# Clearing the routed rows' memory in four portions instead of six

**Trace summary.** One profiled execution on the slowest core, in us unless ns is written; L12 is line 12 of the kernel. 1 busy time (PEld: TensorE's weight loads), 2 busy tenths in 40 slices (PEclk: granted clock), 3 DMA queues, 4 the chain that ended last, 5 costly groups with the idle time before them and its releaser, 6 DMA issues. The chain is left out here.

```text
span 1865.7 us, 41267 instructions
## 1 busy us (share of the span) xinstructions
PE 1670.6 (90%) x15356; PEld 729.3 (39%) x15356; DVE 1477.0 (79%) x2202; ACT 1392.7 (75%) x2697; POOL 664.8 (36%) x1052
## 2 busy tenths in 40 slices
PE   3799998999999998998395899999999999998994
PEld 2222222222222236898282222222223222237893
DVE  4999988999999973544555999999999999935544
ACT  4499987998999996443234599999999999985441
POOL 4700033143244224575014600042433144243762
PEclk9899999999999999999697899999999999999997
DMA  3333324211011105675202211111111121025776
GB/s 118 114 104 124 129 88 147 71 56 49 25 49 38 26 17 153 196 254 164 90 1 84 94 37 26 30 41 34 43 42 28 26 58 46 9 67 177 237 234 202
DMA packets 105718, 164.50 MB, mean 88 GB/s; under 512 B 38144, under 2 KB 65280, under 8 KB 105520
## 3 DMA queue, kind: packets, MB, share of 16 engines
q1 hardware_dynamic: 96432, 143.14, 25.0%
q0 software_dynamic: 9088, 18.76, 2.8%
HBM read 98.35 MB, written 57.42 MB: 83 GB/s over the span
## 5 line engine op out<-in xcount | busy, mean ns | idle before, releaser
L1097 DVE TENSOR_REDUCE nmax<-ps 128x2 f32<-128x1024 f32 x1024 | 1177.0, 1218 | 76.6 <-PE ps L1671 75.7
L918 ACT ACTIVATE pbuf<-ps 128x512 f32<-128x512 f32 x2048 | 1107.3, 596 | 89.2 <-PE ps L1657 68.7
L1686 PE MATMUL ps<-pbuf,vst 128*32 128x256 f32 x8192 | 655.7, 392 | 25.9 <-ACT ct L895 25.9
L1671 PE MATMUL ps<-ks,qs 48*128 48x512 bf16 x2048 | 398.1, 386 | 32.7 <-DVE nmax L1097 24.4
L1657 PE MATMUL ps<-qs,ks 51*128 51x512 bf16 x2048 | 409.5, 388 | 8.1 <-DMA qs<-nm_scratch 5.9
L1686 PEld LDWEIGHTS ps<-pbuf,vst 128*32 128x32 f32 x8192 | 164.4, 108 | 390.1 <-issue 214.6
L1657 PEld LDWEIGHTS ps<-qs,ks 51*128 51x128 bf16 x2048 | 103.5, 92 | 433.2 <-ACT pbuf L918 378.1
L967 ACT ACTIVATE mh<-ps,wt 128x256 f32<-128x256 f32 x312 | 126.0, 471 | 140.9 <-PE ps L1794 140.9
L600 POOL CAST nm<-negm 128x16 bf16<-128x16 f32 x64 | 13.1, 205 | 503.3 <-DVE negm L1105 502.9
L743 POOL DMA_INDIRECT y_scratch<-ysb,goes x156 | 151.3, 970 | 82.5 <-DVE ysb L1452 46.6
L1806 PE MATMUL ps<-wt,mh 128*128 128x128 f32 x1248 | 151.8, 275 | 0.0
(11 more groups left out here) (240 smaller groups left out, 1146.1 us busy)
## 6 DMA issues: line engine op xcount, KB each, us to landing
wt<-in_w SPq DMA_DIRECT2D x78, 578.0 KB
rows_scratch<-wt SPq DMA_DIRECT2D x52, 417.5 KB, 4.6
part_scratch<-qkv SPq DMA_DIRECT2D x32, 384.0 KB, 2.6
ks<-part_scratch SPq DMA_DIRECT2D x384, 32.0 KB
qs<-part_scratch SPq DMA_DIRECT2D x384, 32.0 KB
xt<-rows_scratch SPq DMA_DIRECT2D x78, 130.0 KB
qkv<-y_scratch SPq DMA_DIRECT2D x16, 512.0 KB, 7.1
qkv<-ct SPq DMA_DIRECT2D x240, 16.0 KB
```

Of the source, the lines that this page charges most:

```text
L918: act.activation(pbuf[:, step % 3, u, :], ps[:, s_bank(i), :], ACT.Exp, scale=SCALE).then_inc(s_taken, 1)
L1097: dve.tensor_reduce(nmax[:, half, kh, 4 * j + 2 * u:4 * j + 2 * u + 2], ps[:, bank:bank + 2, :], AX.X, ALU.max, negate=True).then_inc(max_ ...
L1671: last = mm(ps[:, bank + hb, :], qs[G % 3][rows, pair, first:first + P], ks[G % 3][rows, pair, kh * 512:kh * 512 + 512], start=True, stop= ...
L1686: last = mm(ps[32 * u:32 * u + 32, PV_BANK, cut], vst[G % 2][:, s % 8, u, :], pbuf[:, (G * 16 + s) % 3, u, cut], start=(s % 8 == 0 and par ...
```

**Old kernel.**

| | before |
|---|---|
| device time, median of 3 runs | 1869.67 us (1868.51 to 1872.27) |
| profiled execution | 1867.51 us, its span 1865.7 us |
| mean granted TensorE clock | 0.967 of full |
| busy: PE / DVE / ACT / POOL | 1670.6 / 1477.0 / 1392.7 / 664.8 us |
| DMA moved | 164.50 MB, mean 88 GB/s |
| clears, issued by SyncE (L506) | 52 transfers of 417.5 KB, 118.8 to 328.5 us |
| first scatter of routed rows (L714) | 374.8 us |

**Reference program.**

```python
def ffn(x):
    h = layernorm(x, g1, b1)
    q, k, v = h @ Wq, h @ Wk, h @ Wv                      # 16 heads of 8
    attn = softmax(q k^T / sqrt(8))                       # per head, 1024 x 1024
    x = x + (attn v) @ Wo
    xt = layernorm(x, g2, b2)
    wts, idx = top_k(softmax(xt @ Wg), 2); wts /= sum(wts)
    ye = gelu(xt @ W1[e] + b1[e]) @ W2[e] + b2[e]         # chosen experts only matter
    return x + sum_k wts[k] * ye[idx[k]]

x = x + 0.5 * ffn(norm(x))
x = x + retention(norm(x))                                # decay 0.96875, causal
x = x + 0.5 * ffn(norm(x))
```

**Change tried.** The clears are divided over groups 0 to 3 of the first layer, 13 pieces in each, where they were divided over groups 0 to 5 in portions of 8, 9, 9, 8, 9 and 9 pieces. The same 52 transfers write the same bytes, at the same place within a group, and nothing else is changed.

```diff
@@ -495,8 +495,8 @@
                     if g < 0:
                         for c in range(6, CHUNKS):
                             write_parts(layer, c)
-                    if layer == 0 and 0 <= g < 6:
-                        clear_rows(range(CLEARS * g // 6, CLEARS * (g + 1) // 6))
+                    if layer == 0 and 0 <= g < 4:
+                        clear_rows(range(CLEARS * g // 4, CLEARS * (g + 1) // 4))
 
             def clear_rows(pieces):
 
```

**Predicted.** VectorE's maxima were taken to set the pace, with SyncE's queue nearly full and late by the end of group 3. About 14 us of added lateness less 4 us in group 5 gave +10 us: 1880.0 us, range 1874.5 to 1885.5 us.

**Effect.** The edit cost 0.82% of the run time.

The kernel takes 1884.8 us (median of 4 runs, 1881.32 to 1886.75) where it took 1869.09 us beside it (4 runs, 1867.31 to 1872.27): 15.7 us more, a ratio of 1.0082 with a 95% interval from 1.005 to 1.0115. The profiled execution took 1885.03 us, 17.5 us more than the one before the change; its span is 1883.2 us and the mean granted TensorE clock 0.957.

The account below looks back on a forecast made before the run.

Parts of the forecast that it names:

- The queue is nearly full; 18 more pieces go straight into its lateness: SyncE's queue, first layer: only 4.1 us of waiting across the first four portions, so 18 more pieces before group 4 delay it.
- 18 x 1.015 = 18.3 us less 4.1 us of slack gives 14 us of lateness: SyncE's queue before group 4: 18 added pieces at the median hold of 1.015 us, minus slack, leave about 14 us.
- The whole lateness falls on the path, as a stall of roughly 15 us in group 4, part of it perhaps earlier: TensorE's wait for group 4's transposed maxima at 255.94 us grows from 2.87 to roughly 15 us, part perhaps in group 3.
- Group 5's stall goes, worth 3 to 5 us; group 5's portion is worth nothing: TensorE's 3.00 us stall in group 5 goes, gaining 3 to 5 us; removing group 5's own portion gains nothing.
- The sum of +10 us: Whole kernel: +14 - 4 = +10 us; low end +7 us if a piece costs 0.88 us.
- The lower clock that was named as a possible addition: TensorE: a longer stall may add a lower clock for some microseconds; no size was put in the sum.
- The rival: Groups 1 to 4: time between landing and use absorbs the lateness; only group 5's stall goes, giving 1865.5 us; no separate chance.

**Why the kernel became slower, and the prediction held.**

**The main cause.** Putting 18 more clears into the first four groups held SyncE's queue longer than it had room for, and the row maxima, which the same queue carries to TensorE, came late. The first four portions held the queue for 49.7 us in place of 29.4 us (6.82 + 7.90 + 7.90 + 6.81), and by group 4 the queue was 21.5 us late. TensorE then stood still for the maxima for 2.92, 3.44 and 10.29 us in groups 2, 3 and 4. Groups 2 to 4 took 20.0 us longer, group 5 5.6 us less, and the kernel 15.7 us more (1884.8 against 1869.09 us). The test of it: with the portions of groups 0 to 3 left as they were, the other 18 pieces issued before the attention, and the queue held longer by register loads without any traffic, the kernel took 1881.98 us, ratio 1.0063 (1.0042 to 1.0084) to the kernel before, with stalls of 2.75, 2.98 and 8.28 us in the same groups. Its hold was somewhat longer than in the changed kernel, 55.2 us. Without the added hold that kernel took 1865.6 us, ratio 0.9996 (0.9979 to 1.0014).

**"The queue is nearly full; 18 more pieces go straight into its lateness": right.** The 4.1 us for which SyncE had waited for the maxima between the portions vanished entirely, and each of the first three portions was followed at once by a transpose whose data was ready.

**"18 x 1.015 = 18.3 us less 4.1 us of slack gives 14 us of lateness": the term that was mis-sized.** The lateness was 21.5 us. The median of 1.015 us mixes the quick issues at the head of a portion with the rest; a piece at the end of a portion cost (12.43 - 6.82) / 5 = 1.12 us in group 0 and (12.63 - 7.90) / 4 = 1.18 us in group 1, so that the 18 cost 20.3 us. That less 4.1 us is 16.2 us, and 5.3 us of the measured lateness remain, for which the sum had no term. 4.2 us of them are small transfers that land later behind a longer portion: from the issue of the transpose behind a portion to the next write it took 4.88, 5.03 and 4.99 us after the change and 2.28, 3.74 and 4.65 us before it. The other 1.1 us are spread over waits that were not followed up.

Splitting every piece in two transfers shows that the hold goes mainly by bytes: 26 half pieces held the queue for 14.2 to 15.8 us where 13 whole ones took 12.1 to 12.6 us, and the kernel took 1889.63 us. During the portions the DMA engines were busy for 0.93 to 0.98 of the time at 359 to 380 GB/s. The Trainium skill (DMA: Bandwidth & Descriptors, Specifications) states a limit of about 358 GB/s between memory and one core; the trace lies up to 6% above that, and for this kernel the measured rate decides.

**"The whole lateness falls on the path, as a stall of roughly 15 us in group 4, part of it perhaps earlier": right, and also in group 2.** The stalls are 2.92 + 3.44 + 10.29 = 16.7 us, where groups 2 to 4 had 2.87 us before the change, and these groups lost 20.0 us for 21.5 us of lateness. About 2 us of the 2.87 us go with the late landing of one small write just ahead of it, which took 3.4 us in the trace of before and 1.4 us after the change; that this is more than a difference between single executions is not shown.

**"Group 5's stall goes, worth 3 to 5 us; group 5's portion is worth nothing": right on the stall, its worth is not settled.** Group 5 went from 44.4 to 38.8 us in the traces, 5.6 us. Group 6 took 40.3 us in both. With only these two portions taken out of their groups and issued before the attention, group 5 also took 38.8 us, but that kernel's median was only 1.7 us below the kernel before (1865.6 against 1867.33 us), within its interval of none. So the gain of 5.6 us is what single executions show, and the device time does not confirm it.

**The sum of +10 us was 5.7 us short of the measured +15.7 us.** The 1884.8 us lie inside the stated range of 1874.5 to 1885.5 us around 1880.0 us, but near its end. By the traces groups 2 to 4 cost 6.0 us more than the 14 us that were put in, for which the lateness of 21.5 us accounts, group 5 gave 1.6 us more than the 4 us put in, and 0.9 us had arisen before the first clear.

**The clock.** The lower clock that was named as a possible addition did appear behind the longest stall: after TensorE had stood idle up to 276.31 us, the stretch from 276 to 282 us ran at a granted clock of 0.50, the lower level of 1.2 GHz, where the stretch from 255 to 260 us behind the shorter stall of before shows 0.66. Behind the stall of group 2, from 184 to 190 us, it was 0.52, where the same stretch of before shows 1.00. What this alone cost was not measured.

**The rival.** That landing and use lie far enough apart to absorb the lateness is refuted from group 2 on. What the time between them did absorb is group 1: it is the only one in which a longer portion lay just ahead and TensorE did not wait for the maxima.

**What stays open.** How much of the 15.7 us belongs to traffic itself. The hold alone, somewhat longer than in the changed kernel (55.2 against 49.7 us), gave a similar lateness (23.1 us) and 11.8 us. The same traffic in bursts that hold the queue less gave 8.7 us of lateness and 1874.94 us, ratio 1.0024 (1.0008 to 1.004); that run changed hold and place together. The two intervals of the hold alone and of the changed kernel overlap, so no remainder can be stated. That traffic can hurt without any hold was seen where GpSimd issued the clears just ahead of the maxima's transfers: 1878.65 us, ratio 1.0057 (1.0036 to 1.0077). The Trainium skill (DMA: Bandwidth & Descriptors, Issuing engines are not separate DMA queues) says that transfers of all issuing engines run on the same 16 DMA engines, and that another issuer saves only the time of issuing; the trace agrees with the first part, as the queue went on only 6.7 us after the issue of a 12 KB write there, in place of 1.4 us. The Trainium skill calls the issuing time usually small relative to the transfer; here the measurement decides otherwise: issuing 13 pieces held SyncE's queue for 12.1 to 12.6 us, in which the DMA engines were busy with them for 0.93 to 0.98 of the time.

**What to carry to other kernels.**

When background transfers share a queue with small transfers that an engine waits for, add up the queue's time per round of the pipeline: here 28 us of other work and 7.9 us of clears in a round of 36.5 us left 0.6 us, and 12.6 us of clears built up 4.4, 6.2 and 5.7 us of lateness from one portion to the next. A wait of the queue for its data is its slack; when that row vanishes, everything added is late, and the lateness is carried to the place where some engine first lacks the data: here TensorE in group 2, with the longest stall in group 4. Price further transfers in a burst by the last of the burst and not by the median of all, and look at what stands right behind them, whichever engine issues them.

**What the hardware showed that was not expected.**

- Three issues of 417.5 KB transfers took 1.48 to 1.52 us together at the head of a burst, and a whole portion of 13 took 12.1 to 12.6 us, with 1.12 to 1.18 us for each further piece at its end. For 427520 bytes that is an estimate of 362 to 382 GB/s, and the DMA engines moved 359 to 380 GB/s in these portions: issuing slowed down to the pace of the bytes, and a portion of 13 occupied SyncE's stream for nearly as long as its transfers lasted.
- Issued by GpSimd, the same 13 pieces occupied its stream for only 6.93 to 7.16 us, but SyncE's small write beside them was seen as landed only 6.5 to 6.8 us after its issue, in place of 1.4 us.
- A load of one number into a register on SyncE took 0.57 us in a row of 28 (16.0 us) and 0.70 us in a row of ten behind clears (7.0 us), more than the 0.43 us that its three instructions take by their own durations.
